# Slot searches of one tile each beside the first product, and part of them moved into the routing tail

**Trace summary.** How to read it: one execution, slowest core, us unless ns; L and a number is a source line. 1 busy time by engine, 2 the same in 40 slices (tenths; PEclk the granted TensorE clock), 3 DMA queues, 4 the chain that set the end, 5 groups by cost and what they waited for, 6 DMA issues and landing times.

```text
span 1003.7 us, 21636 instructions
## 1 busy us (share of the span) xinstructions
PE 835.7 (83%) x6421; PEld 674.9 (67%) x6421; DVE 660.6 (66%) x4036; ACT 324.3 (32%) x887; POOL 546.5 (54%) x758
## 2 busy tenths in 40 slices
PE   5789999999999999998557899898888699688900
PEld 3678888878887777776435677888766457545800
DVE  2299899999989999989942454654445344245423
ACT  0134344444433455433220111322211145523700
POOL 5266566666556666653672245007664577775065
PEclk9788899998978899878555775999877799889955
DMA  9243454544321554410185464446699599489533
GB/s 323 93 147 138 171 206 149 207 169 163 110 101 50 165 157 145 136 44 19 54 259 166 149 216 162 131 132 162 211 356 375 210 291 308 163 285 353 186 108 90
DMA packets 81579, 177.21 MB, mean 177 GB/s; under 512 B 12952, under 2 KB 38232, under 8 KB 78648
## 3 DMA queue, kind: packets, MB, share of 16 engines
q1 hardware_dynamic: 56088, 120.62, 36.5%
q10 hardware_dynamic: 14112, 32.12, 8.3%
q0 software_dynamic: 11264, 23.09, 7.8%
HBM read 94.25 MB, written 81.53 MB: 175 GB/s over the span
## 4 chain that ended last, share of the span: by engine, by line
PE 36%; DVE 34%; POOL 12%; issue 11%; DMA 4%; ACT 1%; SPq 1%; POOLq 0%; DVEq 0%; ACTq 0%
DVE work L1388 12%; DVE top L1382 9%; PE bank L1241 9%; PE bank L1226 6%; PE bank L1296 5%; PE bank L1298 4%; PE bank L1243 3%; POOL slots_x L694 3%; POOL early L749 3%; PE bank L1282 3%; DVE s_hit L1501 2%; PE bank L1005 1%; DVE place L1641 1%; PE bank L985 1%; POOL eqbd L625 1%
## 5 line engine op out<-in xcount | busy, mean ns | idle before, releaser
L1388 DVE MATCH_REPLACE8 work<-top,work 128x68 f32<-128x68 f32 x896 | 179.4, 212 | 0.0
L1641 DVE COPY place<-bank 96x512 f32<-96x512 f32 x98 | 66.3, 686 | 123.2 <-PE bank L1226 122.8
L1382 DVE MAX8 top<-work 128x8 f32<-128x68 f32 x896 | 129.0, 214 | 7.4 <-ACT tru L800 6.4
L1241 PE MATMUL bank<-f_all,place 96*64 96x128 f32 x1024 | 98.7, 355 | 16.3 <-DVE place L1641 16.3
L694 POOL DMA_INDIRECT slots_x<-early,s_all x68 | 66.1, 972 | 72.4 <-DVE s_all L1514 53.3
L749 POOL DMA_INDIRECT early<-slots_h,s_all x68 | 65.1, 957 | 70.9 <-DMA slots_h<-m_y 50.4
L1650 DVE COPY place<-bank 128x256 f32<-128x256 f32 x98 | 40.9, 423 | 92.3 <-PE bank L1282 92.1
L1241 PEld LDWEIGHTS bank<-f_all,place 96*64 96x64 f32 x1024 | 78.2, 181 | 32.3 <-DVE place L1641 18.4
L749 POOL DMA_INDIRECT early<-slots_y,s_all x68 | 65.3, 960 | 54.1 <-DMA slots_y<-m_y 31.2
L985 PE MATMUL bank<-early,xp 128*128 128x192 f32 x432 | 87.6, 364 | 7.2 <-DMA xp<-in_a_x 5.7
L756 POOL DMA_INDIRECT slots_g<-early,s_all x68 | 66.2, 974 | 48.7 <-DVE early L1670 30.4
(11 more groups left out here) (186 smaller groups left out, 1748.8 us busy)
## 6 DMA issues: line engine op xcount, KB each, us to landing
early<-slots_x SPq DMA_DIRECT2D x49, 384.0 KB, 3.6
slots_y<-m_y ACTq DMA_DIRECT2D x49, 384.0 KB
slots_h<-m_y ACTq DMA_DIRECT2D x49, 256.0 KB
early<-slots_g SPq DMA_DIRECT2D x49, 256.0 KB
f_all<-in_f_know SPq DMA_DIRECT2D x16, 768.0 KB, 6.3
r_all<-in_r_know SPq DMA_DIRECT2D x16, 768.0 KB, 9.3
slots_x<-zero SPq DMA_DIRECT2D x28, 360.0 KB, 3.9
slots_x<-zero SPq DMA_DIRECT2D x28, 336.0 KB, 3.8
```

The lines of the kernel that those rows point to most:

```text
L1241: last = nc.tensor.matmul(into[rows, t * R:(t + 1) * R], m_xT[u][0:HALF, t, c, rows], matrix, start=(c == 0), stop=(c == 1))
L1382: last = nc.vector.max(top8[:, c, :], work[:, par, c, :])
L1388: last = nc.vector.match_replace(work[:, par, c, :], top8[:, c, :], work[:, par, c, :], TAKEN)
L1641: nc.vector.tensor_copy(m_flat[u][0:HALF, :], turn_bank[u][0:HALF, :]).then_inc(sem["m_xt0"], 1)
```

**Starting point.**

| what | value |
|---|---|
| median of 3 runs | 1001.2 us (1000.31 to 1010.59) |
| profiled execution: its own time, and its span | 1005.43 us, 1003.7 us |
| busy: PE, DVE, ACT, POOL | 835.7, 660.6, 324.3, 546.5 us |
| mean granted TensorE clock | 0.834 |
| first product, part 0, from the first transposes to the last copy | 538.6 to 672.9 us |
| last copy of the first product, part 1 | ends at 789.1 us |
| GB/s in the page's slices from 728 to 778 us | 356, 375 (one slice is 25.1 us) |

**Task.**

```python
def topk_sparsify(weights, k):
    topk_vals, topk_idx = jax.lax.top_k(weights, k)
    one_hot_mask = jax.nn.one_hot(topk_idx, weights.shape[-1])
    sparse = (one_hot_mask * topk_vals[..., jnp.newaxis]).sum(axis=-2)
    return sparse / (sparse.sum(axis=-1, keepdims=True) + 1e-08), topk_idx

w_fk, _ = topk_sparsify(softmax(logits_fk), 4)            # first choice
w_rk, _ = topk_sparsify(softmax(logits_rk), 4)            # second choice
all_h = einsum('bsd,ndr->bsnr', x, f_know);   h = einsum('bsnr,bsn->bsr', all_h, w_fk)
all_out = einsum('bsr,nrd->bsnd', h, r_know); out = einsum('bsnd,bsn->bsd', all_out, w_rk)
```

**Patch.** Behind the choices of the last tiles, in the routing tail, VectorE now searches the second choices of part 0 (five calls, nine tiles). Beside part 0's first product it searches the first and then the second choices of part 1, one tile per call, 16 calls spread over the 25 groups; before, these were calls of two tiles, and four of them stood beside part 1. `form_weights` moves ahead of the first product. The warming products of TensorE ahead of it are 14 in place of 7.

```diff
--- before.py
+++ after.py
@@ -1254,7 +1254,7 @@
 
             pe.wait_ge(sem["tiles_known"], 2)
             pe.wait_ge(sem["sent0"], 16 * K4 * PARTS[0][1])
-            for n in range(WARM // 2):
+            for n in range(WARM):
                 nc.tensor.matmul(bank[6][:, 0:2 * P], lower_b[:], ident[:].bitcast(BF16), start=True, stop=True)
             pe.wait_ge(sem["f_in0"], 16 * (LATE - EARLY))
             for g in range(2):
@@ -1699,26 +1699,22 @@
                     t_choose(LOAD_AT[b - 2])
                 if b in LOAD_AT:
                     t_stats(LOAD_AT[b])
+                first = 2 * (b - BATCH - 2)
+                if first < PARTS[0][1]:
+                    find_slots(1, first, min(2, PARTS[0][1] - first))
             form_peaks()
             form_counts(1)
             form_base(1)
             take_tiles(1)
 
-            for n in range(PART_GROUPS[0]):
-                turned_first(FIRST_GROUP[0] + n)
-                if n == 4:
-                    form_weights()
-                if n in (4, 7, 10, 13):
-                    find_slots(0, PARTS[1][0] + (n - 4) // 3 * 2, 2)
-                if n in (16, 18, 20, 22, 24):
-                    find_slots(1, n - 16, min(2, PARTS[0][1] - (n - 16)))
-
-            def sum_and_find(n):
-                first_sum(n)
-                if n % 2 == 0:
-                    find_slots(1, PARTS[1][0] + n, 2) if n < 8 else None
-
-            beside(turned_first, 1, range(*PARTS[0]), sum_and_find)
+            def find_late(n):
+
+                late = NT - PARTS[0][1]
+                find_slots(n // late, PARTS[1][0] + n % late, 1)
+
+            form_weights()
+            beside(turned_first, 0, range(2 * (NT - PARTS[0][1])), find_late)
+            beside(turned_first, 1, range(*PARTS[0]), first_sum)
             dve.wait_ge(sem["m_mm0"], GROUPS * PAIRS)
             beside(turned_second, 0, range(*PARTS[1]), first_sum)
             beside(turned_second, 1, range(*PARTS[0]), output)
```

**After the run.** New time over old: 0.962, so faster.

The changed kernel takes 959.9 us (median of 4, 952.95 to 961.19) beside 1000.75 us for the kernel before in the same comparison (median of 4): a ratio of 0.962, 95% interval 0.951 to 0.973. The profiled execution took 960.5 us, its span is 958.8 us. (Ratios compare undisturbed runs alone, so they need not be the quotient of the medians.)

The account below looks back on a forecast made before the run. It took the first product's TensorE-VectorE hand-over, slowed by search stalls and the low clock behind them, as what the change shortens, with DMA limiting part 1's end: 1001 - 19 - 5 - 14 + 3 = 966 us, 945 to 989 in 8 cases of 10.

Parts of the forecast that it names:

- A two-tile search costs its stall and about six slow pairs: First product: a 4.3 us search stalls TensorE, then pairs cost 2.9 us instead of 1.6; about 8 us per search.
- a one-tile search a stall of about 0.9 us: First product: a 2.75 us search leaves a 0.9 us stall about every 6 us, with the clock expected at 1.00.
- The own-matrix groups save 19 us: Part 0: three slow stretches go; some 25 pairs at 1.6 us with 7 stalls, 47 us in place of 66.
- The spill groups save 5 us of stalls: Part 0's spill groups: four two-tile stalls go, saving 5 us.
- Part 1 saves 14 of some 25 us: Part 1: four searches and their slow stretches go; 14 us counted, as its last 50 us had DMA nearly full.
- The bound it named: Part 1's last 50 us: DMA nearly full, 356 and 375 GB/s in two slices, and the same bytes still needed.
- The tail costs 3 us: Routing tail: last two searches end near 533, past 529.17; with seven more warming products the first product starts 3 us later.
- The way to the other side: Part 0: 0.9 us stalls keep the clock low; about 33 us longer, kernel 1022 us; slower was given 0.05.

Follow-up runs that it names:

- the repeat: The kernel before run once more, unchanged, to see how far its stages repeat: 1000.29 us.
- the three variants of the changed kernel: The changed kernel with searches joined to two tiles (977.86 us), with 7 warming products (955.5 us), or with part 1's second searches put back (976.09 us).
- the one without the pause: The kernel before, its 7 warming products waiting for the first rows, so no pause precedes the first transposes: 995.68 us, ratio 0.992.

**Why the prediction was right.**

The prediction was 966 us, 945 to 989; the time is 959.9 us, ratio 0.962 (0.951 to 0.973). Its direction and its main mechanism held. Two of its terms came out larger in the profiles that were compared, but profiles of one and the same kernel differ by about as much, so the closeness of the sum is in part luck. (A pair is four transposes, VectorE's copy of them and 16 products; the own-matrix groups of a part are its 16 groups that take the matrices in order, the spill groups its others.)

**The cause, stated outright.** A search of two tiles keeps VectorE from its next copy for so long that TensorE stands still for 2 to 4 us beside own-matrix groups, and the granted clock then, with few exceptions, drops from 2.4 to 1.2 GHz, with the stall or within about 2 us behind it, mostly for several pairs. A search of one tile leaves stalls of at most 0.9 us, and the clock stays up. With the searches beside part 0 joined to two tiles and all else as changed, the kernel took 977.86 us in place of 959.9; its own-matrix groups took 79.8 us at a mean clock of 0.72, against 62.8 at 0.99, and the 16 products behind the first joined search 1.98 us, against 1.09. TensorE's idle time in these groups was 6.7 us joined and 8.1 us in single searches: idle time is not what was won, the clock is. The second half of the gain is part 1: with its four two-tile searches put back the kernel took 976.09 us, and part 1 117.7 us at a clock of 0.83, against 99.3 at 0.93.

**Step by step.**

- *A two-tile search costs its stall and about six slow pairs, some 8 us; a one-tile search a stall of about 0.9 us.* Right in kind, and right for one tile: after the change TensorE waited ten times beside own-matrix groups, 8.1 us in all and 0.9 us at the longest, and the clock kept 0.99. For two tiles the size came from windows that stop early: 1.8 us of the stall lie up to 599 us, but all of it is 2.37 us, and the slow stretch goes on past 617 us, to 622. In that profile two stalls, of 3.87 and 2.37 us, were followed by seven and eight sets of 16 products at half clock:

```profile
568.00:589.00 21.00, 20.47 (x142) 15.70 (x144) 9.03 (x32) 2.68 (x7) 10.56 (x11) 0.51 0.55 171
599.00:622.00 23.00, 22.45 (x157) 17.19 (x157) 9.75 (x33) 2.68 (x7) 11.95 (x13) 0.50 0.44 151
```

  With its stall and 1.3 us for each slow pair, each of the two cost some 13 us there (an estimate from these rows). In the kernel before profiled again, one stall of 2.38 us was followed by eight such sets and another by a single one.
- *The own-matrix groups save 19 us, since 25 of their 32 pairs lose three slow stretches.* Mis-sized in its parts: 23.3 us against the profile that was shown, about 25 for the same work. The 25 pairs leave out seven at the start, so the sum kept the some 19 us at half clock with which that first product begins; behind them the profile has the two slow stretches above, not three, and they are longer than the prediction had them. The same program profiled again was at the full clock 4.8 us after its first transposes, and these groups took 78.5 us, not 86.1. Against that execution the change saves 15.7 us, about 17 for the same work. Seven warming products in place of 14 in the changed kernel gave 955.5 us and the full clock within about 2 us, so the added warming products are not needed for the fast start there. The page "TensorE: Matmul & The Clock Gate" of the Trainium skill, section "What's actually happening", says of the warm-up that "it's run-variable". That the two executions differ, 19 and 4.8 us, agrees with it, while 19 us is far longer than the warm-up described there, and here the measurement decides.
- *The spill groups save 5 us of stalls.* Right: TensorE was idle in them for 0.7 us in place of 5.2, 4.5 us less. The stage itself fell from 47.5 to 41.0 us, but 2 us of that is one pair that falls ahead of the cut after the change. The clock had been 1.00 in these groups all along, so here the stalls are the whole of it.
- *Part 1 saves 14 of some 25 us, since DMA has to carry the same bytes.* 17.6 us against the profile shown, 22.5 against the repeat (121.8 us). With seven warming products in place of 14 and the same searches part 1 took 103.8 us, 13.1 less than in the profile shown, so the runs do not show that 14 was too small. The bound it named is real. TensorE's waits in part 1 after the change:

```profile
PE bank L1226 <- DMA early<-slots_x: 8.0, 4, 5.3
PE bank L1243 <- DVE place L1641: 0.5, 1, 0.5
```

  The waits for VectorE are gone, and 8.0 us of waiting for token rows have come in their place; around the longest, from 714 to 724.2 us, DMA moved 408 GB/s. That longest one, 5.3 us up to 724.2, put the clock at 0.50 for the ten us behind it. So part of what the searches gave was handed to DMA.
- *The tail costs 3 us, since two more searches stand ahead of the counting.* The counting began 4.3 us later and the first product 3.0 us later. That the two starts differ by just this is partly luck: over all profiles the first product began between 526.7 and 541.7 us, and in the three variants of the changed kernel at 532.4, 533.6 and 536.2 us, beside 538.6 and 535.7 us in the two profiles of the kernel before. A cost of 3 us in the time of the kernel is not shown.
- *The way to the other side, stalls so frequent that the clock never rises,* did not come: the clock was 1.00 in every window of 10 us from 550 to 650 us. (Its own sum, 32 pairs at 2.9 us and 18 at 4, is 165 us in place of 134, some 31 us and not 33.)

What stays open: how long a stall can be before the clock falls. Beside own-matrix groups it stayed up behind stalls of up to 0.9 us and beside spill groups behind those of up to 1.3 us; beside own-matrix groups of part 0 it fell, at once or within about 2 us, behind each of the 13 stalls of 2.37 us or more in five profiles. But in part 1 it stayed up behind two of the five stalls of 2.57 or 2.58 us (in the kernel before with 14 warming products, and in the one without the pause) and fell behind the other three, so the length of the stall alone does not decide it. Two waits for token rows in part 1 do not settle it either: behind one of 1.77 us, with seven warming products, the clock stayed up, and behind one of 1.90 us, with joined searches, it fell. Nor is it shown what moving five of the searches ahead of the first product is worth by itself, as no run moved them alone.

**What to carry to other kernels.**

When an engine serves TensorE in turn with other work, the piece of other work is to be sized so that TensorE's buffers nearly bridge it; smaller pieces with more work in all can be faster, since a long stall is paid again in the products behind it. Look in the windows for the granted clock and the time of the same 16 products on either side of a stall, and not at idle time alone. And profile the kernel before twice ahead of counting a slow stretch as something that a change leaves or takes away.

**What the runs showed of the hardware that was not expected.**

The time for which the clock stayed low with TensorE almost fully busy differed widely: 19 us in one execution of the kernel before and 4.8 us in another, at the same place in the program. Behind stalls it was again so: within one execution of the kernel before, two stalls of 2.38 us were followed by eight sets of 16 products at half clock and by one. A stall of 2.37 us was enough to bring the clock down, with TensorE busy for 13.3 of the 13.6 us ahead of it. It did not always fall with the stall, and not behind every stall of that length: behind one of 2.38 us the next 16 products still ran at the full clock, 1.09 us, and the transposes after them at half, 1.10 in place of 0.68 us; behind one of 2.58 us in part 1 the clock stayed up for the next 20 us. Seven and fourteen warming products gave the same own-matrix time in the changed kernel, 62.9 and 62.8 us.
